# Gated delta-rule attention on eight cores: the chunk levels and the block inverse in 32x32 array tiles instead of 64x64

## The chip, the cores and the metric

One Trainium2 chip, all 8 cores, each with two of the sixteen batch rows and no exchange between cores. The metric is the device time in microseconds of the slowest core for one execution.

## What is computed

Per batch row (256 tokens, model width 256) a layer norm feeds a gated delta-rule attention with 16 heads of 128 and a small feed-forward part with ternary weights; both are added to the input. Cut to what matters here:

```python
q, k, v = (silu(conv4(xn @ W)) for W in (Wq, Wk, Wv))       # per head, 256 x 128
q, k = l2norm(q) * 128 ** -0.5, l2norm(k)
g = exp(-softplus(xn @ Wfa @ Wfb + dt_bias) * exp(A_log))   # decay per key channel
def step(S, (qt, kt, vt, gt, bt)):
    S = S * gt[:, None]
    delta = (vt - kt @ S) * bt
    S = S + outer(kt, delta)
    return S, qt @ S
o = rmsnorm(o) * norm_w * sigmoid(xn @ Wga @ Wgb)
return x + o @ Wo + ffn(xn)
```

## The kernel before

The scan over 256 tokens is replaced by chunks of 128 tokens (`NC = 4` chunks per core, two for each batch row). Inside a chunk the causal matrices (key times key with decay, `L`, and query times key with decay, `AQ`) are built by levels: at level `h` (1, 2, 4, ... 128) the second half of each block of `2h` tokens meets its first half. `KQ` holds keys and queries scaled by the decay from their half's start, `KL` keys scaled to their half's end; between two levels VectorE (`up`, L1122) rescales `KQ` and GpSimd (`up`, L1430 for the decay `G`, L1438 for `KL`) rescales `KL`. Both are single buffers and each is needed by the matmuls of the next level. VectorE's `masks` then takes a level's products out of PSUM: the key part times a mask times -beta into `L` (L1138), the query part by a predicated copy into `AQc` (L1142). The scaled masks `mb` come from GpSimd (L1461).

The inverse of the unit triangular matrix I - L is built by doubling, `T = T + T L T`, for blocks of 2, 4, 8, 16, 32 and 64. One doubling at `h` is a matmul stage `inv_m` (L448), a copy of its product to `M` by ScalarE (L844), a matmul stage `inv_t` (L464), and an addition into `Tm` by VectorE (L1169); a VectorE transpose (L1173) makes `Tt` from `Tm`. Doublings up to 32 work on 64-token blocks; `inv_m64` and `inv_t64` join two of them to a chunk of 128, ScalarE copies the blocks into `Tx` (L851, L862), and `solve_0`, `solve_x`, `solve_1` and `output` (L491, L498, L506, L514 to L516) use it.

All small matmuls take 64-token blocks: `chunk_halves()` lists 4 chunks times 2 halves, so a stage is 8 fp32 matmuls; the trace keeps two records (and two weight loads) for each, so 16 records. For `inv_m` and `inv_t` these stand in two 64x64 tiles of the array, for the levels, the diagonal (L392) and the norm sums (L385, L532) in two tiles of 128 rows by 64 columns.

The order on every engine is written out by hand in `step(a, b, c, d, e, p)`: while head `a` goes through the levels, head `b` before it goes through inverse, solve and output, `c` after it through projections and convolutions, `d` (two before) gets its norms and is scaled, `e` (two after) has its gate projected and weights split. PE's order in a steady step:

```python
for h in LEVELS[1:]:
    if b: inv_m(b, 1 - p, h)
    ...level(a, h), at h = 2 out_norms(d), at h = 4 spread(d) ...
    if b: inv_t(b, h)
    dense(fill[h][1])     # a projection of c or the gate of b
```

then `m64`, `lv64`, `t64`, `lv128`, `solve_0`, `v_turn`, norms and diagonal of `c`, `solve_x`, level 1 of `c`, `solve_1`, `proj_g`, `output`. GpSimd's order in a step is: small columns, `up(a, 2)`, masks, `scales(d)` (`rr`, L1469), `up(a, 4)`, masks, `up(a, 8)`, `gate_sum` of `c` (L1443), `norms(a)` (`nh`, L1454), `up(a, 16)`, `up(a, 32)`, the weight split of `e` (L1475), `up(a, 64)`, `up(c, 1)`, masks of `c`, `out_squares(b)` (L1448). Step 0 also holds the feed-forward part, step 15 and the tail behind it hold the output projections of the heads (L685).

Of the kernel before, what the change touches and what calls it, by code (L numbers as in the profile page):

```python
# [9 lines left out]
U32 = mybir.dt.uint32  # L10
# [4 lines left out]
P = 128  # L15
# [15 lines left out]
LEVELS = (1, 2, 4, 8, 16, 32)  # L31
NLEV = len(LEVELS)

# [11 lines left out]
K_ID64 = K_ID + P  # L45
K_SM = K_ID64 + H
K_OSC = K_SM + NLEV * SB
# [24 lines left out]
def constants():  # L72
# [4 lines left out]
    c[i, K_ID64 + i % H] = 1  # L77
    for n, h in enumerate(LEVELS):
        for j in range(SB):
            t = (j // h) * 2 * h + h + j % h  # L80
            c[:, K_SM + SB * n + j] = (i % H // (2 * h) == t // (2 * h)) & (i % (2 * h) < h)
# [7 lines left out]
def build(nc, x_d, wh_d, wgb_d, sm_d, wfg_d, wb_d, wo_d, nw_d, wup_d, wgt_d, wdn_d, const_d, out_d):  # L89

    ctx = ExitStack()
    with ctx:
# [44 lines left out]
        def free_slots(h0, n):  # L137
# [29 lines left out]
        mb = sb("mb", [P, NLEV, NC, SB])  # L167
# [6 lines left out]
        AQc = sb("AQc", [P, NC, H])  # L174
# [3 lines left out]
        Tm = sb("Tm", [P, NC, H])  # L178
        Tt = sb("Tt", [P, NC, H])
        M = sb("M", [P, NC, H])  # L180
# [26 lines left out]
                    "ksq_ok", "kodd_ok", "v_norm", "q64_ok", "aq_ok", "ax_ok",  # L207
# [12 lines left out]
            "levels_mm": [f"lv{h}_mm" for h in (*LEVELS, 64, 128)],  # L220
            "inverse_m_ok": [f"m{h}_ok" for h in LEVELS[1:]],
            "inverse_m_mm": [f"m{h}_mm" for h in LEVELS[1:]],
# [127 lines left out]
        def _(pe):  # L350
# [29 lines left out]
            def key_norms(u):  # L380


                now(pe, u, "ksq_ok", "cv3_q")
                for c, t0, rows in chunk_halves():
                    last = mm(bY[rows, (NC + c) * H:(NC + c) * H + SUMS], ksq[:, t0:t0 + H], const(K_ONES, SUMS), start=True, stop=True)  # L385
                last.then_inc(S["ssk_mm"], 1)

            def diagonal(u):

                now(pe, u, "silu_k", "silu_q", "cv3_q")  # L390
                for c, t0, rows in chunk_halves():
                    last = mm(bY[rows, c * H:(c + 1) * H], kq[:, 0, t0:t0 + H], kq[:, 1, t0:t0 + H], start=True, stop=True)  # L392
# [13 lines left out]
            def level(u, h):  # L406
# [13 lines left out]
                for c, t0, rows in chunk_halves():  # L420
# [3 lines left out]
                last.then_inc(S[f"lv{h}_mm"], 1)  # L424

# [9 lines left out]
            def level128(u):  # L435

                now(pe, u, "kq128", "kl128", "ev32")
# [5 lines left out]
            def inv_m(u, p, h):  # L443
# [3 lines left out]
                for c, _, rows in chunk_halves():  # L447
                    last = mm(bM[rows, c * H:(c + 1) * H], L[p][rows, LEVELS.index(h), c, :], Tm[rows, c, :],  # L448
                              start=True, stop=True)
                last.then_inc(S[f"m{h}_mm"], 1)  # L450

            def inv_t(u, h):
# [5 lines left out]
                if h == 32 and u.h == 0:  # L458
                    pe.wait_ge(S["res_ok"], 2)
                if h == 32:  # L460
                    before(pe, u, "og_ok")
                for c, _, rows in chunk_halves():
                    if h < 32 or rows.start == 0:
                        last = mm(bT[rows, c * H:(c + 1) * H], Tt[rows, c, :], M[rows, c, :], start=True, stop=True)  # L464
                    if h == 32:
                        last = mm(bS[rows, c * H:(c + 1) * H], M[rows, c, :], Tt[rows, c, :], start=True, stop=True)  # L466
                last.then_inc(S[f"t{h}_mm"], 1)

            def inv_m64(u, p):

                constant_wait(pe)
                now(pe, u, "k64_ok", "s32_ok")
                for c in range(NC):
                    last = mm(bM[64:128, c * 64:(c + 1) * 64], LT64[p][0:64, c, :], Tm[0:64, c, :],  # L474
# [1129 lines left out]
```

## Time and profile before

| | us |
|---|---|
| median of 3 runs (545.2 to 546.42) | 545.65 |
| the profiled execution, own time | 545.28 |
| its span, slowest core (core 5) | 543.4 |
| spans of the eight cores | 539.0 to 543.4 |
| busy in the span: PE / PE weight load | 499.0 / 393.8 |
| busy in the span: DVE / ACT / POOL | 395.9 / 340.0 / 326.4 |

Names in the profile: PE is TensorE's matmuls, PEld its weight loads, DVE VectorE, ACT ScalarE, POOL GpSimd. A row of the timeline gives start and duration in us of one instruction or of a merged run of like ones (x16), with the idle time before it and who ended it in square brackets. Matmuls are pipelined: each record of a run lasts 0.2 us or more and overlaps the next.

### The profile page before, as it was taken

Reading aid. Unit: us, or ns where it says so; the run is one execution under the profiler, and the core shown is the slowest. Engines: PE = TensorE matmul, PEld = TensorE weight load, DVE = VectorE, ACT = ScalarE, POOL = GpSimd, SP = SyncE. Lnnn points to the kernel's source line nnn. Section 1 sums busy time; section 2 is a strip of 40 time slices with the busy share of each in tenths; the row PEclk is TensorE's granted clock in tenths of the full one; section 3 lists DMA queues with packets and bytes.
Section 4 is the critical chain, followed back from the end, with each engine's and each line's share of the span. In section 5 each row is a group of like instructions: output and inputs, shape, how many; then the busy total and the mean of one; then the engine's idle time right before and its main releaser. Section 6 shows DMA issues by size and latency. Waiting matters only on the chain.

```text
span 543.4 us, 17471 instructions; the slowest of 8 cores (539.0 to 543.4 us)
## 1 busy us (share of the span) xinstructions
PE 499.0 (92%) x6738; PEld 393.8 (72%) x6738; DVE 395.9 (73%) x901; ACT 340.0 (63%) x701; POOL 326.4 (60%) x438
## 2 busy tenths in 40 slices
PE   1966687999999999999999999999999999999995
PEld 1555576777777777777777777777777777777774
DVE  5997775978787878787878787878787878643212
ACT  2455474677777777777777777777777776514120
POOL 2157594767676767676767676767676766551101
PEclk9988798999999999999999999999999999999999
DMA  7910001010101010101010101010101000000001
GB/s 233 310 41 2 0 2 35 7 37 7 36 8 36 8 36 6 38 7 35 8 36 7 37 6 37 8 35 8 37 6 36 7 3 8 1 2 6 1 2 40
DMA packets 6417, 16.51 MB, mean 30 GB/s; under 512 B 960, under 2 KB 3136, under 8 KB 5824
## 3 DMA queue, kind: packets, MB, share of 16 engines
q1 hardware_dynamic: 6336, 15.39, 9.0%
q8 instruction: 55, 0.90, 0.7%
q14 instruction: 26, 0.21, 0.1%
HBM read 14.86 MB, written 0.52 MB: 28 GB/s over the span
## 4 chain that ended last, share of the span: by engine, by line
PE 78%; issue 9%; DVE 7%; DMA 3%; POOL 2%; SPq 1%; ACT 0%; POOLq 0%; DVEq 0%; ACTq 0%
PE bank L422 10%; PE bank L448 9%; PE bank L464 8%; PE bank L356 7%; PE bank L358 4%; PE bank L357 4%; PE bank L439 3%; PE bank L526 3%; DMA slots<-wdn_dram 3%; PE bank L685 3%; PE bank L539 3%; PE bank L466 2%; PE bank L514 2%; PE bank L431 2%; PE bank L474 2%
## 5 line engine op out<-in xcount | busy, mean ns | idle before, releaser
L1430 POOL TENSOR_TENSOR G<-G 128x256 f32<-128x256 f32 (+2 forms) x96 | 66.3, 691 | 82.3 <-PE bank L422 58.9
L1086 DVE SCALAR_TENSOR_TENSOR acc<-bank,sm,acc 128x510 f32<-128x510 f32 x144 | 106.4, 739 | 12.3 <-ACT acc L778 11.1
L1122 DVE TENSOR_TENSOR KQ<-KQ,G 128x512 f32<-128x512 f32 (+1 forms) x112 | 77.0, 688 | 32.7 <-PE bank L431 20.6
L1438 POOL TENSOR_TENSOR KL<-KL,G 128x256 f32<-128x256 f32 x96 | 69.7, 726 | 5.0 <-PE bank L431 5.0
L448 PEld LDWEIGHTS bank<-Tm,L 64*64 64x64 f32 x1280 | 43.9, 134 | 33.3 <-issue 31.7
L844 ACT ACTIVATE M<-bank 128x256 f32<-128x256 f32 x80 | 30.3, 379 | 57.5 <-PE bank L448 57.1
L1461 POOL TENSOR_TENSOR mb<-cst,b2n 128x128 f32<-128x128 f32 x96 | 48.8, 527 | 19.5 <-DVE b2n L1109 19.5
L464 PE MATMUL bank<-M,Tt 64*64 64x64 f32 x1152 | 59.6, 224 | 0.2 <-issue 0.2
L422 PE MATMUL bank<-KQ,KL 128*64 128x64 f32 x1280 | 55.3, 229 | 2.8 <-POOL KL L1438 1.7
L1448 POOL TENSOR_TENSOR osq<-osq,qsq 128x512 f32<-128x512 f32 x16 | 20.6, 1285 | 61.6 <-ACT osq L909 61.6
L448 PE MATMUL bank<-Tm,L 64*64 64x64 f32 x1280 | 54.5, 224 | 1.0
L422 PEld LDWEIGHTS bank<-KQ,KL 128*64 128x64 f32 x1280 | 44.3, 138 | 14.4 <-issue 10.3
L464 PEld LDWEIGHTS bank<-M,Tt 64*64 64x64 f32 x1152 | 47.2, 134 | 8.6 <-issue 3.7
L356 PE MATMUL bank<-xh,whi 128*128 128x512 f32 x96 | 48.2, 502 | 1.6 <-DVE acc L1086 1.6
L1169 DVE TENSOR_TENSOR Tm<-bank,Tm 128x128 f32<-128x128 f32 (+1 forms) x80 | 23.0, 287 | 33.1 <-PE bank L464 23.0
L778 ACT ACTIVATE acc<-bank,sm 128x512 f32<-128x512 f32 x48 | 33.0, 687 | 19.3 <-issue 15.4
L357 PE MATMUL bank<-xl,whi 128*128 128x512 f32 x96 | 38.7, 403 | 0.0
L1475 POOL TENSOR_TENSOR wlo<-wraw,whi 128x896 fp32r<-128x896 f32 x16 | 33.8, 2110 | 7.8 <-ACT whi L915 7.8
L358 PE MATMUL bank<-xh,wlo 128*128 128x512 f32 x96 | 38.3, 398 | 0.0
L896 ACT ACTIVATE U<-bank,b 128x128 f32<-128x128 f32 x64 | 20.0, 364 | 25.6 <-PE bank L506 20.5
L685 PE MATMUL bank<-wo,OG 128*128 128x256 f32 x128 | 34.9, 396 | 0.8 <-DVE OG L1200 0.8
L1142 DVE COPY_PREDICATED AQc<-cst,bank 128x128 f32<-128x128 uint32 x96 | 31.9, 332 | 0.0
(154 smaller groups left out, 1196.1 us busy)
## 6 DMA issues: line engine op xcount, KB each, us to landing
wraw<-wh_dram SPq DMA_DIRECT2D x16, 448.0 KB, 3.4
wo<-wo_dram SPq DMA_DIRECT2D x1, 2048.0 KB, 20.4
slots<-wup_dram SPq DMA_DIRECT2D x1, 1024.0 KB, 10.5
slots<-wgt_dram SPq DMA_DIRECT2D x1, 1024.0 KB, 13.3
slots<-wdn_dram SPq DMA_DIRECT2D x1, 1024.0 KB, 15.8
wgb<-wgb_dram SPq DMA_DIRECT2D x16, 64.0 KB, 1.8
xt<-x_dram SPq DMA_DIRECT2D x1, 512.0 KB, 4.6
out_dram<-xt SPq DMA_DIRECT2D x2, 256.0 KB, 2.1
```

The source lines that it names most:

```text
L356: mm(bnk[:, :], whi[p][:, cols], hi, start=first, stop=False)
L357: mm(bnk[:, :], whi[p][:, cols], lo, start=False, stop=False)
L358: return mm(bnk[:, :], wlo[p][:, cols], hi, start=False, stop=last)
L422: last = mm(bnk[rows, c * H:(c + 1) * H].rearrange("p (k n h) -> p k n h", k=2, h=h), left[:, t0:t0 + H], right, start=True, stop=True)
L448: last = mm(bM[rows, c * H:(c + 1) * H], L[p][rows, LEVELS.index(h), c, :], Tm[rows, c, :], start=True, stop=True)
L464: last = mm(bT[rows, c * H:(c + 1) * H], Tt[rows, c, :], M[rows, c, :], start=True, stop=True)
L685: last = mm(out_cols(out_bank, c), OG[:, u.h, c * P:(c + 1) * P], wo[:, u.h, :], start=(u.h == 0 and c % 2 == 0), stop=(u.h == HEADS - 1 a ...
L1086: STT(a, s, sm[:, c0 + 3 - j:c0 + 4 - j], a, ALU.mult, ALU.add).then_inc(S[f"cv{j}_{n}"], 1)
L1122: TT2(o, o, g, ALU.mult).then_inc(S[f"kq{2 * h}"], 1)
L1430: GT(G[2 * h][:, :].unsqueeze(2), g2[:, :, 0, :], g2[:, :, 1, :], ALU.mult)
L1438: GT(o, s, g, ALU.mult).then_inc(S[f"kl{2 * h}"], 1)
L1461: last = GT(mb[:, n, :, :], const(K_SM + SB * n, SB).unsqueeze(1).to_broadcast([P, NC, SB]), b2n[:, :].unsqueeze(2).to_broadcast([P, NC, S ...
```

## The change

The small matmuls go from 64-token to 32-token blocks, and from two array tiles to four.

- `quarters()` takes the place of `chunk_halves()` in levels 1 to 16, in `inv_m` and `inv_t` up to 16, in the diagonal and in both norm sums: 16 matmuls instead of 8 (32 records), each with 32 weight columns, and with 32 moving columns where there were 64 (the norm sums move 4). The tiles are 32x32 (inverse) or 128x32 (levels, sums).
- `L`, `Tm`, `Tt`, `M`, `AQc` and the masks hold 32 columns per chunk instead of 64 (masks 16 instead of 32), so the instructions of VectorE, ScalarE and GpSimd on them have half as many elements. Level 32 leaves the list: five masked levels, five scaled masks.
- Level 32 is a join like level 64: `level32` on PE (8 matmuls, 128x32 tiles, 64 moving columns), `masks32` on VectorE (two multiplications into `LT32`), `level32` on ScalarE (two copies into `AQ`).
- The doubling at 32 joins two 32-blocks: `inv_m32` (8 matmuls) and `inv_t32` (12, as before), in 32x32 tiles. VectorE copies the products out: one copy to the new `Tm64`, two to `Tx`. The transpose at 16 becomes four transposes, straight into `Tx`.
- ScalarE's `whole_chunks` (two copies of 256 elements behind `m64`) goes; `half_chunks` (two copies of 128 elements into `Tm64`) comes in behind `M` of 32; `queries` is four copies instead of two.
- ScalarE's order behind `M` of 32 changes from `silu k, key_squares, gate2, silu q, ..., inv_m64, whole_chunks, inv_t64` to `half_chunks, silu k, silu q, inv_m64, level32, gate2, key_squares, ..., inv_t64`.

```diff
-LEVELS = (1, 2, 4, 8, 16, 32)
+LEVELS = (1, 2, 4, 8, 16)
+INVERSE = (2, 4, 8, 16, 32)
+BHALF = SB // 2
...
-        mb = sb("mb", [P, NLEV, NC, SB])
+        mb = sb("mb", [P, NLEV, NC, BHALF])
-        L = [sb(f"L{p}", [P, NLEV, NC, H]) for p in range(2)]
+        L = [sb(f"L{p}", [P, NLEV, NC, SB]) for p in range(2)]
+        LT32 = [sb(f"LT32_{p}", [P, NC, SB]) for p in range(2)]
...
+        def quarters():
+            return [(c, c * P + q * SB, slice(q * SB, (q + 1) * SB)) for c in range(NC) for q in range(P // SB)]
+        def joins():
+            return [(c, c * P + s * H, slice(s * H, s * H + SB), slice(s * H + SB, (s + 1) * H)) for c in range(NC) for s in range(2)]
...
             def level(u, h):
-                for c, t0, rows in chunk_halves():
-                    right = halves(KQ[:, :, t0:t0 + H], h)[:, :, :, 1, :]
-                    last = mm(bnk[rows, c * H:(c + 1) * H].rearrange("p (k n h) -> p k n h", k=2, h=h),
-                              left[:, t0:t0 + H], right, start=True, stop=True)
+                for c, t0, rows in quarters():
+                    right = halves(KQ[:, :, t0:t0 + SB], h)[:, :, :, 1, :]
+                    last = mm(bnk[rows, c * SB:(c + 1) * SB].rearrange("p (k n h) -> p k n h", k=2, h=h),
+                              left[:, t0:t0 + SB], right, start=True, stop=True)
+            def level32(u):
+                now(pe, u, "kq32", "kl32", "ev8")
+                for c, t0, first_rows, _ in joins():
+                    last = mm(bA[first_rows, c * H:(c + 1) * H].rearrange("p (k h) -> p k h", k=2),
+                              KL[:, t0:t0 + SB], KQ[:, :, t0 + SB:t0 + H], start=True, stop=True)
...
             def level128(u):
-                now(pe, u, "kq128", "kl128", "ev32")
+                now(pe, u, "kq128", "kl128", "ev32", "q32_ok")
...
+            def inv_m32(u, p):
+                now(pe, u, "ev32", "t16_ok")
+                for c, _, first_rows, second_rows in joins():
+                    last = mm(bM[second_rows, c * SB:(c + 1) * SB], LT32[p][first_rows, c, :], Tm[first_rows, c, :],
+                              start=True, stop=True)
+            def inv_t32(u):
+                now(pe, u, "m32_ok", "s16_ok")
+                before(pe, u, "og_ok")
+                for c, _, first_rows, second_rows in joins():
+                    whole = Tx[second_rows, c, second_rows]
+                    if first_rows.start == 0:
+                        mm(bT[second_rows, c * SB:(c + 1) * SB], whole, M[second_rows, c, :], start=True, stop=True)
+                    last = mm(bS[first_rows, c * SB:(c + 1) * SB], M[second_rows, c, :], whole, start=True, stop=True)
             def inv_m64(u, p):
-                now(pe, u, "k64_ok", "s32_ok")
+                now(pe, u, "k64_ok", "t32_ok", "tm_ok")
...
+            def masks32(u, p):
+                now(ve, u, "lv32_mm", "b2_ok")
+                older(ve, u, "m32_mm")
+                for _, _, r, _ in joins()[0:2]:
+                    last = TT2(LT32[p][r, :, :], bA[r, 0:NC * H].rearrange("p (c k s) -> p c k s", c=NC, k=2)[:, :, 0, :],
+                               b2n[r, :].unsqueeze(2).to_broadcast([SB, NC, SB]), ALU.mult)
+                last.then_inc(S["ev32"], 1)
...
-                if h < 32:
-                    now(ve, u, f"t{h}_ok")
+                now(ve, u, f"t{h}_ok")
+                if h < 16:
                     nc.vector.transpose(Tt[:, :, :], Tm[:, :, :]).then_inc(S[f"s{h}_ok"], 1)
                 else:
-                    cols = halves(Tt[:, :, :], h)[:, :, :, 1, :]
-                    TT2(cols, halves(bS[:, 0:NC * H].rearrange("p (c s) -> p c s", c=NC), h)[:, :, :, 1, :], cols, ALU.add)\
-                        .then_inc(S[f"s{h}_ok"], 1)
+                    before(ve, u, "u1_mm")
+                    for _, _, r in quarters()[0:P // SB]:
+                        last = nc.vector.transpose(Tx[r, :, r], Tm[r, :, :])
+                    last.then_inc(S["s16_ok"], 1)
+            def inv_t32(u):
+                now(ve, u, "t32_mm")
+                before(ve, u, "m64_mm")
+                nc.vector.tensor_copy(Tm64[SB:H, :, 0:SB], bT[SB:H, 0:NC * SB].rearrange("p (c s) -> p c s", c=NC))\
+                    .then_inc(S["t32_ok"], 1)
+                for _, _, r, t in joins()[0:2]:
+                    last = nc.vector.tensor_copy(Tx[r, :, t], bS[r, 0:NC * SB].rearrange("p (c s) -> p c s", c=NC))
+                last.then_inc(S["s32_ok"], 1)
```

## Rows read from the trace of the kernel before

**Rows 1.** The page: the chain that ended last, share of the span by engine.
```profile
PE 78%; issue 9%; DVE 7%; DMA 3%; POOL 2%; SPq 1%; ACT 0%; POOLq 0%; DVEq 0%; ACTq 0%
```

**Rows 2.** One step: length, then busy us of PE, PEld, DVE, ACT, POOL.
```profile
281.10:308.20 27.10, 26.70 (x402) 21.09 (x401) 21.74 (x52) 20.04 (x41) 19.00 (x26) 1.00 0.07 22
```

**Rows 3.** Timeline of PE: first stage (`m2`) of steps 1, 8 and 15.
```profile
91.86 0.68 PE L448 MATMUL bank<-Tm,L 64*64 64x64 f32 x16
...
281.11 0.68 PE L448 MATMUL bank<-Tm,L 64*64 64x64 f32 x16
...
471.44 0.68 PE L448 MATMUL bank<-Tm,L 64*64 64x64 f32 x16
```

**Rows 4.** Timeline of PE inside `inv_t` at 32, where two lines alternate.
```profile
269.79 0.24 PE L464 MATMUL bank<-M,Tt 64*64 64x64 f32 x1
269.80 0.27 PE L466 MATMUL bank<-Tt,M 64*64 64x64 f32 x1
...
270.04 0.22 PE L464 MATMUL bank<-M,Tt 64*64 64x64 f32 x1
...
270.51 0.22 PE L464 MATMUL bank<-M,Tt 64*64 64x64 f32 x1
```

**Rows 5.** Timeline of PE: 128-column records in `output`; `m64` in one tile.
```profile
280.13 0.39 PE L516 MATMUL bank<-AQ,U 128*128 128x128 f32 x2
...
280.80 0.39 PE L516 MATMUL bank<-AQ,U 128*128 128x128 f32 x2
...
298.78 0.68 PE L474 MATMUL bank<-Tm,LT 64*64 64x64 f32 x8
```

**Rows 6.** Groups of that step, forms apart: busy us, mean ns of one.
```profile
L1461 POOL TENSOR_TENSOR mb<-cst,b2n 128x128 f32<-128x128 f32 x6 | 3.1, 536 | 1.1 <-DVE b2n L1109 1.1
...
L844 ACT ACTIVATE M<-bank 128x256 f32<-128x256 f32 x5 | 1.9, 378 | 1.8 <-PE bank L448 1.8
L1173 DVE STREAM_TRANSPOSE Tt<-Tm 128x256 f32<-128x256 f32 x4 | 1.8, 445 | 0.1
...
L870 ACT ACTIVATE AQ<-bank 64x128 f32<-64x128 f32 x2 | 0.5, 266 | 0.0
```

**Rows 7.** Timeline of POOL in that step.
```profile
281.89 1.29 POOL L1448 TENSOR_TENSOR osq<-osq,qsq 128x512 f32<-128x512 f32 x1 [2.06 <-ACT osq L909]
...
284.28 0.74 POOL L1438 TENSOR_TENSOR KL<-KL,G 128x256 f32<-128x256 f32 x1
284.98 0.76 POOL L1461 TENSOR_TENSOR mb<-cst,b2n 128x128 f32<-128x128 f32 x2
285.70 1.02 POOL L1469 TENSOR_TENSOR rr<-st,cst 128x4 f32<-128x4 f32 x1
...
291.22 0.24 POOL L1430 TENSOR_TENSOR G<-G 128x32 f32<-128x32 f32 x1 [2.43 <-PE bank L422]
...
292.51 1.27 POOL L1443 TENSOR_TENSOR gbuf<-gbuf,grel 128x512 f32<-128x512 f32 x1
293.75 1.01 POOL L1454 TENSOR_TENSOR nh<-ssk,cst 128x4 f32<-128x4 f32 x1
...
294.91 0.62 POOL L1438 TENSOR_TENSOR KL<-KL,G 128x256 f32<-128x256 f32 x1
...
296.99 0.70 POOL L1430 TENSOR_TENSOR G<-G 128x8 f32<-128x8 f32 x1 [1.00 <-PE bank L422]
...
298.23 2.09 POOL L1475 TENSOR_TENSOR wlo<-wraw,whi 128x896 fp32r<-128x896 f32 x1
```

**Rows 8.** Timeline of PE: the spread, levels 32 and 128, `solve_x`.
```profile
287.34 1.05 PE L539 MATMUL bank<-cst,rr 128*128 128x128 f32 x8
...
296.21 0.69 PE L422 MATMUL bank<-KQ,KL 128*64 128x64 f32 x16
...
300.96 1.10 PE L439 MATMUL bank<-KQ,KL 128*128 128x256 f32 x4 [0.31 <-DVE KQ L1122]
...
303.96 0.71 PE L498 MATMUL bank<-U,AX 128*128 128x128 f32 x4
```

More of the change, by code:

```diff
@@ L44 @@
 K_ID = 0
[L45 to L47 removed]
+K_IDB = K_ID + P
+K_SM = K_IDB + SB
+K_OSC = K_SM + NLEV * BHALF
 K_HALF = K_OSC + H
@@ L390, in diagonal @@
                 now(pe, u, "silu_k", "silu_q", "cv3_q")
-                for c, t0, rows in chunk_halves():
-                    last = mm(bY[rows, c * H:(c + 1) * H], kq[:, 0, t0:t0 + H], kq[:, 1, t0:t0 + H], start=True, stop=True)
+                for c, t0, rows in quarters():
+                    last = mm(bY[rows, c * SB:(c + 1) * SB], kq[:, 0, t0:t0 + SB], kq[:, 1, t0:t0 + SB], start=True, stop=True)
                 last.then_inc(S["diag_mm"], 1)
@@ L446, in inv_m @@
                 now(pe, u, f"ev{h}", f"t{h // 2}_ok")
-                for c, _, rows in chunk_halves():
-                    last = mm(bM[rows, c * H:(c + 1) * H], L[p][rows, LEVELS.index(h), c, :], Tm[rows, c, :],
+                for c, _, rows in quarters():
+                    last = mm(bM[rows, c * SB:(c + 1) * SB], L[p][rows, LEVELS.index(h), c, :], Tm[rows, c, :],
                               start=True, stop=True)
@@ L530, in out_norms @@
                 now(pe, u, "os_ok", "og_raw")
-                for c, t0, rows in chunk_halves():
-                    last = mm(bS[rows, c * H:c * H + SUMS], osq[:, t0:t0 + H], const(K_OSC, SUMS), start=True, stop=True)
+                for c, t0, rows in quarters():
+                    last = mm(bS[rows, c * H:c * H + SUMS], osq[:, t0:t0 + SB], const(K_OSC, SUMS), start=True, stop=True)
                 last.then_inc(S["st_mm"], 1)
@@ L843, in inv_m, with half_chunks, level32 @@
                 now(act, u, f"m{h}_mm")
[L844 to L851 removed]
+                A(M[:, :, :], bM[:, 0:NC * SB].rearrange("p (c s) -> p c s", c=NC), ACT.Copy).then_inc(S[f"m{h}_ok"], 1)
+            def half_chunks(u):
+                now(act, u, "t16_ok")
+                before(act, u, "m64_mm")
+                for q in range(2):
+                    r = slice(q * SB, (q + 1) * SB)
+                    last = A(Tm64[r, :, r], Tm[r, :, :], ACT.Copy)
+                last.then_inc(S["tm_ok"], 1)
+            def level32(u, p):
+                now(act, u, "ev32")
+                older(act, u, "o_mm")
+                if u.h < 2:
+                    act.wait_ge(S["zeros_ok"], 1)
+                for _, _, r, t in joins()[0:2]:
+                    last = A(AQ[p][r, :, t], bA[r, 0:NC * H].rearrange("p (c k s) -> p c k s", c=NC, k=2)[:, :, 1, :], ACT.Copy)
+                last.then_inc(S["q32_ok"], 1)
             def inv_m64(u):
@@ L956, in step @@
                 if c:
-                    silu(c, "q")
+                    key_squares(c)
                 spare(a.h, 32)
@@ L1220, in step @@
                     if b:
-                        inv_t(b, h)
-                    masks(a, p, h)
+                        inv_t32(b) if h == 32 else inv_t(b, h)
+                    masks32(a, p) if h == 32 else masks(a, p, h)
                     spare(a.h, h)
@@ L1393, in _ @@
             b, d = pipeline(step)
-            for h in LEVELS[1:]:
+            for h in INVERSE:
                 if h == 2:
                     out_norms(d)
-                inv_t(b, h)
+                inv_t32(b) if h == 32 else inv_t(b, h)
                 if h == 4:
```

120 lines of the change are left out of this document (57 added, 63 removed).

## The prediction

> **What bounds the kernel now.** Read first the chain that ended last: PE holds 78% of it, and issue, which here is mostly PE changing from one shape of matmul to another, 9% [rows 1]. Then the busy time of one step: PE works 26.70 of 27.10 us, VectorE 21.74, ScalarE 20.04, GpSimd 19.00 [rows 2]. So PE is the bound, but the others are at 70 to 80% of the same step, each in an order written by hand with waits into the others: PE can't get much shorter before it meets them. The timeline gives the period: `m2` of step 1 starts at 91.86, of step 15 at 471.44, so 14 steps take 27.11 us each [rows 3]; these steps are 380 of 543 us, and the argument is about one of them.
>
> **What a small stage costs.** A stage of 16 records is 0.68 us from its first start to its last end [rows 3]. Two rows say what its length is made of. `m64` has 8 records in one tile and takes the same 0.68 [rows 5]: 16 records in two tiles cost what 8 in one tile cost, so the tiles run beside each other and the turns in one tile count. Inside `inv_t` at 32 the two lines alternate over two tiles: their first records start 0.01 us apart, and from 270.04 to 270.51 one tile takes 8 turns, 0.059 us each [rows 4]. With 128 columns six records take 280.80 - 280.13, so 0.112 us each [rows 5]. Twice the columns for 0.053 more: a turn is a fixed 0.006 plus 0.053 per 64 columns, and with 32 columns it should be 0.032. This is an estimate, a straight line drawn through two points to a third outside them.
>
> **The change on PE.** A stage of 32 records in four tiles is again 8 turns, if four tiles run as two do: it saves 7 x 0.027 = 0.19 and a little at its end, 0.2 us of about 0.61 from start to next start. Such stages in a step: levels 1 to 16 (5), `m2` to `m32` (5), `t2` to `t16` (4), two norm sums and the diagonal (3), so 17 x 0.2 = 3.4 us. Level 32 keeps 64 moving columns: nothing. `inv_t` at 32 has 24 records; before, 16 of them share one tile (16 turns x 0.059 = 0.94), now they lie in three (8 turns x 0.032, or 16 if the two tiles that share rows don't overlap): 0.4 to 0.6 less, I take 0.5. PE's step would be 27.1 - 3.9 = 23.2 us.
>
> Bounds on the stage: from below four issues 0.01 apart make a turn of 0.04 at most, hardly other than 0.032. From above, the turn doesn't shrink with the columns, or only two tiles work at a time (16 x 0.032 = 0.51): the stage stays at 0.46 to 0.51 between first and last start. Further out, issue itself is the limit; the mean spacing in today's stages is (0.68 - 0.22)/15 = 0.031 us, and 32 records at that would be 0.95. I take the straight line, as the two lines of [rows 4] start 0.01 apart, much nearer than 0.031.
>
> The Trainium skill (TensorE: Matmul & The Clock Gate, section "Wait — 56ns, not 53.3ns?") says that matmuls never start less than about 25 ns apart however few their columns; by it a stage would be 32 x 0.025 = 0.8 us and the step 17 x 0.34 = 5.8 longer. The starts 0.01 apart in [rows 4] speak against it between tiles; the same page's section "The mechanism" has tiles a few ns apart. Its case is in the rivals.
>
> **The change on the others.** A copy of `M` falls from 0.38 (256 elements) to about 0.27, the price of ScalarE's copy of 128 elements [rows 6]. ScalarE gets two more copies for level 32, two more in `queries`, and two short for two long ones at the chunks: by 0.27 to 0.3 each it gains 0.5 and loses 0.5 to 0.7; I take nothing. VectorE: transposes of 256 elements cost 0.445 [rows 6]; three shrink (to some 0.31), the fourth becomes four (1.2, between 4 x 0.25 and 4 x 0.445); the masks halve and lose a level, against two multiplications for level 32 and three copies. Net some 0.9 less of 21.7, bounds 0 and 1.5. The added VectorE and ScalarE work lies between `t16` and `m64`; there it has v's projection and level 32 as cover, and if it hasn't, `m64` waits by some tenths. GpSimd: 6 scaled masks of 0.54 [rows 6] become 5 of half size, so about 1.5 less, but most of it where GpSimd waits anyway. The four extra transposes queue in front of masks 16 and q's last convolution; who waits are `t32` (`s16_ok`) and silu of q, both with more than 0.5 us to spare.
>
> **Where PE's saving meets another wait.** Take the step that starts with `m2` at 281.11 and count how much earlier than before things come.
> (a) GpSimd starts its squares at 281.89 behind the last output, and this start doesn't move within the step. Behind it come squares, small columns, `up` at 2, masks and `rr`, ending at 285.70 + 1.02 = 286.72 [rows 7], almost without a pause. Half masks save 0.25, an earlier level 2 saves 0.1. `rr` ends at about 286.4; PE's spread at 287.34 [rows 8] would come 1.2 earlier by PE's own sum (6 small stages before it), but its weights need `rr`: with 0.3 from `rr` to the first matmul it starts at 286.7. So -0.6; 0.6 of the saving is a wait.
> (b) From there `t4`, `m8` and level 8 save 0.2 each: the end of level 8 is 1.2 earlier.
> (c) GpSimd starts at 291.22 on that end (idle 2.43 before it). From then it works without pause, `up` 8, `gate_sum`, `nh`, `up` 16, to 294.91 + 0.62 = 295.53 [rows 7]. Level 32 started at 296.21 [rows 8], 0.6 later than `KL` allowed. So level 32 can come 1.2 + 0.6 - 0.1 = 1.7 earlier, and PE's own sum from (b) gives the same 1.7.
> (d) From level 32 GpSimd has 0.70 + 0.61, the weight split of 2.09 and `KL` for 128 [rows 7] before level 128 at 300.96 [rows 8]: the same 4.75 us, whatever PE does. Level 128 is 1.6 to 1.7 earlier.
> (e) From level 128 to `solve_x` 3.0 us [rows 8] go by ScalarE's order (convolution tap, `AQ`, `U`, `AX`), whose lengths stay; from `solve_x` to the next `m2` the solve, `proj_g` and the output, no stage of 32 columns. So all of it, and the next step, comes 1.6 earlier.
> A step is 27.1 - 1.6 = 25.5 us; PE then idles or waits 2.3 of it, nearly all on GpSimd and ScalarE. The last 0.1 I take off for small waits of `t8` and `t16` on `M`.
>
> **The sum.** Steps 1 to 14: 14 x 1.6 = 22.4. Step 15 has output matmuls between all stages, which cover the waits: 14 stages x 0.2 = 2.8 and `t32` 0.5, less 0.4 for (a): 2.9. The tail behind it, covered likewise: 10 stages and `t32` less the first, hidden by a wait: 2.3. The start: 0.4 for step 0's three sums and level 1. Together 28.0 us. The profiled execution took 545.28, so 517.3; it is 0.37 under the median of the runs, so I forecast 517.6 us.
>
> **The rivals.**
> 1. *Issue becomes the bound* (slower). If records can't follow each other faster than today's mean of 0.031 us, 17 stages are 0.5 longer, 8.5 a step; PE bounds it and 15.5 steps' worth is 130 us: 677 us. For it: no stage of today has a lower mean. Against: `m64` with half the records is no shorter, and the 0.01 between tiles [rows 4, 5]. It decides from a mean spacing of 0.016 on, where the stage is as long as today; a little above, at 0.02, it is 17 x 0.15 = 2.6 a step and 586. Chance 0.11. By the skill's 25 ns it would be 16 x 5.8 = 93 us more, some 638; I count this in the same 0.11.
> 2. *Four tiles are no faster than two* (a turn doesn't shrink, or pairs run in turn). The stages stay; `t32`, with fewer turns in its fullest tile, still gives 0.4: 16 x 0.4 = 6, so 539 us, to 546 if a pair-wise stage is 0.05 longer (17 x 0.05 cancels it). Chance 0.09, of which 0.04 within 0.2% of now.
> 3. *The others hold PE harder*: the new order on ScalarE and the four transposes make `m64` or `u0` late by 0.5 to 0.8 us, or (c)'s slack isn't there. A step saves 0.5 to 1.0: 545.3 - 5.6 - 14 x 0.5 (or 1.0) = 533 down to 526. Chance 0.17.
> 4. *The others hold PE less*: GpSimd's instructions get faster when they don't share time with VectorE (its `KL` of 256 elements takes 1.13 and 0.62 in [rows 7]), and the step saves 2.3 to 3.9: 508 down to 485. Chance 0.08.
> 5. The forecast, 17 stages shorter and a step of 25.2 to 25.9 us: 512 to 523. Chance 0.55.
>
> **How the numbers follow.** Faster by over 0.2% (what a measurement of this kernel can tell from no change) are cases 5, 3, 4 and the faster half of 2: 0.85. Within 0.2% 0.04, slower 0.11. The range takes 5, 3, most of 4 and the faster half of 2: 502 to 540.
>
> **What would show it.** Right: a 32-record stage of about 0.5 us from first start to last end; steps 25.5 apart; `rr` as the one that ends PE's wait before the spread; PE idle before level 128 of 0.5 or more, ended by `KL`; GpSimd's wait before `up` at 8 much shorter than 2.43. Wrong: a stage of 0.68 or longer; steps under 24.5 (then the waits of (a) to (d) don't bind) or a PE wait before `m64` that I haven't put in.

## The result, and the profile after

The changed kernel takes 580.94 us (median of 4 runs, 576.82 to 587.94) where the kernel before, run beside it, takes 545.42 (544.88 to 546.42). The ratio is 1.0624, with a 95% interval from 1.0536 to 1.0711: 6% slower, where 517.6 us was forecast. The profiled execution of the changed kernel is the 587.94 one, which is disturbed and stays out of the ratio; where a cause is judged, cores of other runs stand beside it.

The page of the changed kernel: span, busy time of each engine, the granted clock in 40 slices, and the queue that brings the instructions.

```profile
span 586.1 us, 25808 instructions; the slowest of 8 cores (568.4 to 586.1 us)
...
PE 487.0 (83%) x10834; PEld 367.9 (63%) x10834; DVE 403.0 (69%) x966; ACT 340.4 (58%) x765; POOL 305.7 (52%) x422
...
PEclk9989879797969598798889796959698987999999
...
q8 instruction: 87, 1.43, 1.0%
```

The same row of the page of the kernel before:

```profile
PEclk9988798999999999999999999999999999999999
```

PE's busy share has fallen from 92% to 83%, and the row of the clock has dips to 5 to 8 all through the middle, where before it was 9 from the eighth slice on.

The stretches from the first `m2` of step 1 to that of step 15, and from there to the end: first the kernel before, then the changed one (length, busy us of PE, PEld, DVE, ACT, POOL, then the granted clock).

```profile
91.86:471.44 379.58, 372.50 (x5565) 293.61 (x5564) 306.10 (x732) 278.53 (x573) 263.02 (x364) 1.00 0.07 19
471.44:543.44 72.00, 65.01 (x713) 49.92 (x712) 21.12 (x55) 15.42 (x41) 17.17 (x23) 1.00 0.03 10
```

```profile
90.56:520.78 430.22, 369.54 (x9133) 276.35 (x9132) 312.99 (x787) 279.31 (x630) 245.11 (x349) 0.86 0.06 18
520.78:586.14 65.36, 58.14 (x1081) 43.59 (x1080) 21.25 (x63) 14.68 (x45) 16.52 (x22) 1.00 0.03 11
```

The whole loss is in steps 1 to 14: 430.22 for 379.58, so 30.73 us a step for 27.11 [rows 3]. The end, where output matmuls lie between the stages and the clock is 1.00, is 6.6 us shorter, and the start 1.3.

The stages themselves are what was forecast. Timeline of PE in the changed kernel, against [rows 3]: start, us, engine, line, tiles, count.

```profile
90.56 0.45 PE L468 MATMUL bank<-Tm,L 32*32 32x32 f32 x32
...
304.28 0.45 PE L468 MATMUL bank<-Tm,L 32*32 32x32 f32 x32
304.66 0.50 PE L368 MATMUL bank<-xh,whi 128*128 128x512 f32 x1
...
520.78 0.45 PE L468 MATMUL bank<-Tm,L 32*32 32x32 f32 x32
```

32 records last 0.45 us where 16 lasted 0.68, and the next stage starts 0.38 us behind their first. What a step of PE's work costs is best read where nothing disturbs it. In the kernel that differs from the changed one only by a later weight split (experiment 3), core 4 has steps at full clock. The first row is step 1, which has some 40 records fewer than the others (in the kernel before it is short too: 25.31 us busy where the next step has 26.65); the second is step 12:

```profile
86.01:112.91 26.90, 22.45 (x616) 16.04 (x615) 24.26 (x58) 18.92 (x45) 16.10 (x24) 1.00 0.08 24
399.60:427.11 27.51, 23.22 (x657) 17.07 (x656) 22.78 (x56) 20.10 (x46) 17.55 (x25) 1.00 0.08 23
```

PE's work in an ordinary step has gone from 26.7 us [rows 2] to 23.2. So the 14 steps divide as follows. Work at full clock: 22.45 + 13 x 23.22 = 324.3, for 372.5 before, so 48.2 less. PE idle: 430.22 - 369.54 = 60.7, for 7.1 before, so 53.6 more. What is left of the busy time, 369.54 - 324.3 = 45.2 us, is the same work run at the lower clock. The row bounds it: a mean clock of 0.86 is 0.28 of 430.22, or 120 us, at 1.2 instead of 2.4 GHz, and that can cost 60 at most. -48 + 54 + 45 = +51. The work did get shorter by nearly what was forecast, and two losses of about that size came on top.

**Where PE waits.** The waits of PE in these 14 steps of the changed kernel: us in total, times, longest.

```profile
PE bank L508 <- DVE Tm L1239: 18.4, 9, 2.8
PE bank L468 <- DVE Tm L1224: 7.0, 13, 0.9
PE bank L479 <- issue: 6.5, 5, 2.2
PE bank L566 <- POOL osq L1514: 5.0, 13, 0.4
PE bank L368 <- DVE acc L1133: 4.3, 9, 0.8
PE bank L434 <- issue: 4.2, 5, 1.1
PE bank L468 <- issue: 4.1, 4, 1.2
```

In the kernel before, the largest in the same stretch is level 128's 3.4 us for `KQ`. Three kinds can be told apart: `m64` (L508), which waits for the copy of `Tm`, 18.4 us in 9 steps of 14; waits marked "issue" (PE waited for nothing that the profile shows) ahead of or inside the small stages, 14.8 in these three rows; and smaller ones for VectorE and GpSimd.

The first kind in the timeline of the changed kernel. In the kernel before, `up` at 32 was through when the split began, at 298.23 [rows 7]; here is its row there, and then the changed kernel.

```profile
296.94 0.69 DVE L1122 TENSOR_TENSOR KQ<-KQ,G 128x512 f32<-128x512 f32 x1
```

```profile
320.43 2.10 POOL L1541 TENSOR_TENSOR wlo<-wraw,whi 128x896 fp32r<-128x896 f32 x1
...
320.68 2.39 DVE L1169 TENSOR_TENSOR KQ<-KQ,G 128x512 f32<-128x512 f32 x1
320.77 0.40 PE L370 MATMUL bank<-xh,wlo 128*128 128x512 f32 x1
...
323.10 0.28 DVE L1239 COPY Tm<-bank 32x128 f32<-32x128 f32 x1
...
323.64 1.08 PE L508 MATMUL bank<-Tm,LT 64*64 64x64 f32 x8 [2.48 <-DVE Tm L1239]
```

`up` at 32 (KQ, 128x512) takes 2.39 us beside the split, where the same line took 0.69 a few us earlier. The copy that `m64` needs stands behind it on VectorE. And `m64` itself then takes 1.08 us for the 0.68 of [rows 5]. The same stretch by windows shows why:

```profile
317.22:320.20 2.98, 2.51 (x67) 1.50 (x59) 2.87 (x10) 2.72 (x6) 2.06 (x5) 1.00 0.11 30
320.20:323.64 3.44, 0.97 (x9) 0.51 (x4) 3.38 (x4) 0.93 (x2) 2.33 (x2) 0.87 0.07 10
323.64:326.75 3.11, 3.11 (x25) 2.54 (x25) 1.79 (x7) 1.93 (x5) 0.64 (x1) 0.50 0.39 136
326.75:329.47 2.72, 2.72 (x10) 2.36 (x10) 1.14 (x4) 1.49 (x5) 0.42 (x1) 0.50 0.03 6
```

PE works 0.97 of 3.44 us in the second window; the granted clock is 0.87 there and 0.50 in the two windows behind it, in which PE works without a pause.

The second kind, in the timeline of PE in the changed kernel, and the queue of instructions around it (the slices are 0.025 us long):

```profile
284.60 0.46 PE L434 MATMUL bank<-KQ,KL 128*32 128x32 f32 x32
285.12 0.44 PE L479 MATMUL bank<-M,Tt 32*32 32x32 f32 x28
287.77 0.25 PE L479 MATMUL bank<-M,Tt 32*32 32x32 f32 x4 [2.21 <-issue]
```

```profile
DMA  0000000000000000000000900000000000000000
GB/s 0 0 0 0 0 0 0 0 0 0 0 0 0 0 0 0 0 0 0 0 0 0 655 0 0 0 0 0 0 0 0 0 0 0 0 0 0 0 0 0
...
q8 instruction: 1, 0.02, 8.6%
```

The stage stops behind its 28th record, in the midst of a series that waits for no semaphore, and goes on 2.21 us later; a packet of 16 KB on the instruction queue had begun at 285.05. The kernel before has 55 such packets and no stop inside a stage; the changed one has 87 packets and 16 stops inside stages, 13.5 us on this core. If PE's matmul and weight-load records are numbered from the first one on, each of the 16 stops stands ahead of record 187 or 188 of a block of 256, and ends 2.2 to 2.9 us after the start of a packet on that queue.

### The profile page after: what moved, and what is told of

It reads as the page before. It is cut to its first block and busy times, and to the rows that moved or that the text cites. A ratio compares the mean times of both kernels' runs of the same rounds, so it can differ in the third digit from the quotient of the medians.

```text
span 586.1 us, 25808 instructions; the slowest of 8 cores (568.4 to 586.1 us)
## 1 busy us (share of the span) xinstructions
PE 487.0 (83%) x10834; PEld 367.9 (63%) x10834; DVE 403.0 (69%) x966; ACT 340.4 (58%) x765; POOL 305.7 (52%) x422
## 5 line engine op out<-in xcount | busy, mean ns | idle before, releaser
L878 ACT ACTIVATE M<-bank 128x128 f32<-128x128 f32 x80 | 21.9, 273 | 69.3 <-PE bank L468 54.7
L468 PEld LDWEIGHTS bank<-Tm,L 32*32 32x32 f32 x2048 | 23.0, 107 | 32.7 <-issue 31.1
L1527 POOL TENSOR_TENSOR mb<-cst,b2n 128x64 f32<-128x64 f32 x80 | 28.7, 373 | 25.6 <-DVE b2n L1156 25.6
L468 PE MATMUL bank<-Tm,L 32*32 32x32 f32 x2048 | 30.0, 194 | 11.2 <-DVE Tm L1224 7.0
L479 PE MATMUL bank<-M,Tt 32*32 32x32 f32 x2048 | 30.9, 195 | 7.2 <-issue 6.5
L434 PE MATMUL bank<-KQ,KL 128*32 128x32 f32 x2048 | 31.6, 200 | 6.0 <-issue 5.2
L1139 DVE TENSOR_TENSOR KQ<-kq,G 128x1024 f32<-128x1024 f32 x16 | 19.7, 1229 | 22.3 <-PE bank L459 22.3
L434 PEld LDWEIGHTS bank<-KQ,KL 128*32 128x32 f32 x2048 | 24.1, 113 | 16.2 <-issue 13.9
L459 PE MATMUL bank<-KQ,KL 128*128 128x256 f32 x64 | 30.9, 635 | 3.7 <-issue 3.0
L1509 POOL TENSOR_TENSOR gbuf<-gbuf,grel 128x512 f32<-128x512 f32 x16 | 25.9, 1619 | 13.8 <-ACT gbuf L828 13.8
## 6 DMA issues: line engine op xcount, KB each, us to landing
slots<-wgt_dram SPq DMA_DIRECT2D x1, 1024.0 KB, 13.5
```

The lines of the kernel that those rows point to most:

```text
L434: last = mm(bnk[rows, c * SB:(c + 1) * SB].rearrange("p (k n h) -> p k n h", k=2, h=h), left[:, t0:t0 + SB], right, start=True, stop=True)
L468: last = mm(bM[rows, c * SB:(c + 1) * SB], L[p][rows, LEVELS.index(h), c, :], Tm[rows, c, :], start=True, stop=True)
```

## The experiments

Times are medians, of 4 runs where a ratio is given, and each ratio is to the kernel before on the same chip (544.7 to 545.12 us). "Time at half clock" is twice the span times (1 - mean granted clock) of a core. "Idle" is PE's idle time between its first and its last matmul. The "mean core" is the mean over the eight cores of the profiled execution.

**1 and 2. The instructions alone, in the kernel before.** The key norm sums (4 columns, the same values written again and again) are issued 5 times in 64-column tiles, or 8 times in 32-column tiles with both norm sums there.

```diff
-                for c, t0, rows in chunk_halves():
+                for c, t0, rows in chunk_halves() * 5:
```

```diff
-                for c, t0, rows in chunk_halves():
-                    last = mm(bY[rows, (NC + c) * H:(NC + c) * H + SUMS], ksq[:, t0:t0 + H], ...
+                for c, t0, rows in quarters() * 8:
+                    last = mm(bY[rows, (NC + c) * H:(NC + c) * H + SUMS], ksq[:, t0:t0 + SB], ...
```

> The kernel before with the stage of key norm sums issued 5 times instead of once (same result each time), in its 64-column tiles: 4 x 0.467 = 1.9 us of array time and 128 PE instructions more per head. All theories: PE was the bound, so 16 x 1.9 = 30 us more, 575 us, no wait inside a stage, the granted clock as before (0.98). It is the control for b_rep32.

> The kernel before with both norm sums in 32-column tiles, the key norm sums issued 8 times: 7 x 0.26 = 1.8 us of array time more, less 0.4 for the two stages, but 64 x 8 = 512 PE instructions in some 2.1 us. Theory code loading (in the changed kernel PE stood still inside stages, always at the same place of a 256-instruction line, 2.2 to 2.8 us after a 16 KB instruction fetch had started): about two line ends fall into the burst, at least one wait of 1 us or more per head inside a stage of equal matmuls, 585 to 600 us. Rival, the small tiles cost nothing but array time: 545.5 + 16 x 1.4 = 568 us and no such wait. Rival, 32-column tiles by themselves lower the granted clock: clock well under 0.95 also where PE doesn't wait.

Measured: 594.73 us (ratio 1.0916, 1.0894 to 1.0939) and 652.91 (1.1996, 1.1963 to 1.2029), both above what was expected. In the second, with 256 records in one series, PE stops inside it. Its waits, and the timeline of one series:

```profile
PE bank L389 <- issue: 42.9, 23, 2.6
```

```profile
93.84 1.34 PE L389 MATMUL bank<-cst,ksq 128*32 128x4 f32 x140
...
97.22 0.73 PE L389 MATMUL bank<-cst,ksq 128*32 128x4 f32 x62 [2.04 <-issue]
```

These are 42.9 us in 23 stops. All 25 stops inside a stage on this core stand ahead of record 188 of a block of 256 and end 2.2 to 2.9 us after the start of a packet, so they come from supplying instructions and not from the tiles (32 such records alone, experiment 8, have no stop). Packets on the instruction queue count it too: 55, 59, 63 and 87 packets for 17471, 18495 (experiment 8), 19519 and 25663 instructions, so 4 packets for each 1,024 and 256 instructions a packet. The 80 records of the 64-column run go through without such a stop. The theory had 585 to 600 us, and the stops explain only part of the excess: the run also has 126 us at half clock on the mean core, for 17 in the kernel before.

The 64-column run was meant as a control and gave something else. It is 20 us over its expectation, though PE waits no longer than before (29.5 us idle on the profiled core, 30.3 before). By windows of this run, around the series of 80 records at 299.00:

```profile
296.00:299.00 3.00, 2.69 (x24) 2.21 (x20) 2.53 (x6) 2.66 (x9) 1.57 (x3) 1.00 0.45 143
299.00:301.90 2.90, 2.90 (x97) 2.88 (x96) 1.30 (x2) 1.82 (x7) 1.83 (x2) 1.00 0.05 19
301.90:303.30 1.40, 1.40 (x13) 1.12 (x10) 0.08 (x1) 0.00 (x0) 0.00 (x0) 0.50 0.00 0
303.30:306.00 2.70, 2.70 (x23) 2.21 (x21) 2.51 (x8) 0.58 (x3) 1.20 (x2) 0.63 0.02 6
```

Here the clock falls behind a stretch in which PE was busy without a pause, with 4-column matmuls: 63 us at half clock on the mean core, for 17 in the kernel before.

**3. The collision.** GpSimd's weight split stands behind `up` at 64 instead of ahead of it.

```diff
-                if e:
-                    split(e, p)
                 if c and a.h == 0:
                     gate_sum(c)
                 up(a, 64)
+                if e:
+                    split(e, p)
```

> The changed kernel with GpSimd's weight split (2.1 us) moved behind its up at 64. Theory shared port: VectorE's up at 32 took 2.4 instead of 0.7 us in most steps because it ran beside the split; moved, it is 0.7 to 0.9 in all steps, PE's waits before m64 (18 us in the profile) are gone, and 10 to 20 us come back: 560 to 570 us; the code waits inside stages stay. Rival, the split has nothing to do with it: up at 32 stays at 2.4 and the time at 580.

559.88 us (1.0274, 1.0247 to 1.0301): with one instruction moved, 21 us of the 35.5 lost come back between the medians, 19 by the ratios. `up` of 512 elements is overlapped by the split in 8 steps of the changed kernel (2.39 to 2.40 us in 7 of them) and in none here. `m64` still waits 6.7 us in 10 steps.

Most of the gain is clock, not waiting. On the mean core the span falls from 575.2 to 551.4 us: PE's idle time only from 84.1 to 79.0, its busy time, for the same matmuls, from 477.6 to 459.2, and its time at half clock from 113 to 63. One reason why the idle time hardly falls is that the split meets another VectorE instruction in its new place, the one that adds the identity to level 1 of `L` (L1214; L1158 in the kernel before). It takes 1.90 to 1.93 us in 13 steps here (mean 1.61) and 0.34 on the mean in the changed kernel, and `solve_1` (L540) now waits for `R`, 3.7 us in 7 steps.

```profile
L1214 DVE TENSOR_TENSOR Tt<-L,cst 128x128 f32<-128x128 f32 x16 | 25.7, 1606 | 0.0
```

So the collision is in part moved and not removed, and a place for the split that meets no VectorE instruction wasn't tried.

**4. The same with the norm sums back in 64 columns**, for fewer instructions.

```diff
-                for c, t0, rows in quarters():
+                for c, t0, rows in chunk_halves():
```

> a_late with both norm sums back in 64-column tiles: 0.4 us more array time, 64 PE instructions less of 1386 per head. Theory code loading: array time isn't what bounds, so this costs nothing or gains 0 to 8 us against a_late, and fewer waits inside stages. Rival, PE's array time is the bound: 16 x 0.4 = 6 us slower than a_late.

564.7 us (559.67 to 568.41), too spread for a ratio: inconclusive for the time. The trace has 11 stops inside stages, 8.0 us, for 17 and 13.1 in experiment 3, and the time at half clock of the mean core is the same (64 and 63 us): fewer stops alone brought nothing that shows.

**5 and 6. Which way the collision hurts.** On VectorE, the two copies of `inv_t32` go ahead of `up` at 32; once with the split late, once with it where the change has it.

```diff
                 for h in INVERSE:
+                    if b and h == 32:
+                        inv_t32(b)
                     up(a, h)
...
-                    if b:
-                        inv_t32(b) if h == 32 else inv_t(b, h)
+                    if b and h < 32:
+                        inv_t(b, h)
```

> The changed kernel with the weight split behind `up` at 64, and on VectorE the two copies of inv_t32 put ahead of `up` at 32. In the run with the split late alone (559.9 us) the first matmul of m64 (L508) waited for the Tm copy of L1239, in the step at 103 us by 0.77 us, with `up` at 32 (0.68) between the end of t32 and the copies. Theory (PE's step is bound by this wait, and each wait lets the clock fall): m64's wait nearly goes, 0.3 to 0.5 us a step and some clock with it: 548 to 556 us. Rival (level 64 and 128 are held by `up` all the same): 558 to 563 us.

> The changed kernel with only VectorE's order changed (the copies of inv_t32 ahead of `up` at 32); GpSimd's weight split stays where the change has it. Theory (the split makes `up` at 32 take 2.4 us, and the harm comes through m64, which is queued behind it on VectorE): m64 no longer waits for it, the time is near that of the late split, 555 to 568 us. Rival (the harm comes through KQ for level 64, which needs `up` itself): 575 to 585 us as the changed kernel.

559.79 us (1.028, 1.0224 to 1.0336) and 579.26 (1.0611, 1.0575 to 1.0646): nothing gained by either, my theory failed in both and the rival held. With the split where the change has it, the wait moved by one stage (experiment 6):

```profile
PE bank L451 <- DVE KQ L1169: 13.3, 14, 1.6
```

Level 64 (L451) needs what the slow `up` writes, so the queue behind it was only the first place in which it hurt, and this order of VectorE doesn't mend it. Beside experiment 3 this run says something of the clock too. Its PE is idle for as long (79.3 us on the mean core, for 79.0) and runs the same matmuls, yet it has 114 us at half clock, for 63. So the sum of the waits doesn't set the clock here; where they lie and how long each one is makes a difference of 51 us at half clock.

**7. Dense work put in.** In the kernel with the split late, v's first three projection matmuls of 512 columns are issued a second time, ahead of its second three (they write the same sums again).

```diff
                     elif what and c:
+                        if what == "v1":
+                            proj(c, "v", 0, 1 - p)
-                        proj(c, what[0], int(what[1]), 1 - p)
+                        proj(c, what[0], int(what[1]), 1 - p, what == "v0")
```

> The changed kernel with the weight split late, and v's first projection matmuls issued a second time ahead of its second ones, so 3 dense matmuls of 512 columns (1.28 us of PE) more in a step, placed where PE waited before m64. They cover 0.4 to 0.6 us of that wait. Theory (the granted clock falls where TensorE waits or works thinly, and dense work holds it up): time at half clock falls from 78 us on the slowest core to under 50, and the added 15 x 0.8 = 12 us are paid back: 550 to 562 us. Rival (the clock falls for another reason): half clock stays near 80 us and the time is 568 to 575 us.

552.46 us (1.0149, 1.0081 to 1.0216). More work on the busiest engine made it 7.4 us faster (6.8 by the ratios). Cores view, medians of the two dies, of experiment 3 and then of this one:

```profile
die 0 (median of its cores): 549.5 us, clock 0.946
die 1 (median of its cores): 551.1 us, clock 0.943
```

```profile
die 0 (median of its cores): 544.3 us, clock 0.972
die 1 (median of its cores): 546.0 us, clock 0.973
```

Time at half clock halves, from 63 to 32 us on the mean core, while PE's idle time hardly moves (79 to 75). PE's busy time falls by 2.0 us although it has 45 matmuls more to run.

**8. The price of a stage alone.** The kernel before with only its two norm sums in 32-column tiles.

```diff
-                for c, t0, rows in chunk_halves():
-                    last = mm(bS[rows, c * H:c * H + SUMS], osq[:, t0:t0 + H], const(K_OSC, SUMS), ...
+                for c, t0, rows in quarters():
+                    last = mm(bS[rows, c * H:c * H + SUMS], osq[:, t0:t0 + SB], const(K_OSC, SUMS), ...
```

> The kernel before with only its two norm sums in 32-column tiles (32 records for 16, twice a step); all else as before. Theory (the stage price of the prediction, 0.2 us each, and PE's sum the bound): 31 x 0.2 = 6 us less, 538 to 541 us. Rival (two more fetches of instructions a step's worth of 64 records, and stalls in them, or a lower clock): 544 to 552 us.

540.18 us (0.993, 0.9909 to 0.9952): 4.5 us less, where 6 were expected, so 0.15 us for each of 31 stages (their starts are 0.37 us from the next stage's, 0.49 before). It has no stop inside a stage and 16.5 us at half clock, as before. Timeline of its PE, against the 0.64 us of the same sums in the kernel before:

```profile
272.61 0.44 PE L389 MATMUL bank<-cst,ksq 128*32 128x4 f32 x32
272.98 0.69 PE L396 MATMUL bank<-kq 128*64 128x64 f32 x16
```

It is the fastest kernel of this study, 0.7% under the one before and 7% under the changed one.

**9. The control of 7**, the same duplicates in the kernel before (the diff is that of 7).

> The kernel before with v's first projection matmuls issued a second time ahead of its second ones: 3 dense matmuls of 512 columns more in a step. The control of the same edit in the changed kernel, which made that 7 us faster (559.9 to 552.5). Theory (before is bound by PE's work at full clock, with 10 to 20 us at half clock, so dense work has nothing to give back): 15 x 1.2 to 1.3 = 18 to 20 us longer, 562 to 565 us. Rival (the duplicate is cheap in itself, hidden or overlapped, so its gain in the changed kernel says nothing of the clock): 545 to 555 us.

552.38 us (1.0138, 1.0115 to 1.016): 7.5 us slower, where the same edit made the kernel of experiment 3 7.4 faster. The time lies in the range of the rival and not of the theory, because I had priced three such matmuls too high, at 1.2 to 1.3 us. On the mean core PE's busy time grows by 9.9 us for 45 matmuls, 0.22 each, and its idle time falls by 1.2. So the duplicates are not free, and time at half clock stays at 17 us. What turns the sign of the edit between the two kernels is the half clock, 63 to 32 us there and 17 to 17 here.

**10. The control of 3**, the late split in the kernel before (the diff is that of 3).

> The kernel before with GpSimd's weight split moved behind `up` at 64, as in the run that made the changed kernel 21 us faster. Theory (before has no collision of `up` at 32 with the split, but its level 128 waits for KL behind the split): nothing or a small gain, 541 to 546 us. Rival (the late split is worth the same in any kernel, so it isn't the collision that the change brought): 525 to 535 us.

553.03 us (1.0155, 1.0137 to 1.0173): 8.2 us slower, which neither theory expected. A collision was made here that wasn't there. VectorE's L1158 lies beside the split and takes 1.87 us; in the kernel before it stands at 301.23 with 0.43. GpSimd's `up` at 1, behind the split, is slow too, 1.87 us for 0.84:

```profile
303.09 2.08 POOL L1475 TENSOR_TENSOR wlo<-wraw,whi 128x896 fp32r<-128x896 f32 x1
303.58 1.87 DVE L1158 TENSOR_TENSOR Tt<-L,cst 128x256 f32<-128x256 f32 x1 [0.22 <-ACT Tx L862]
...
305.88 1.87 POOL L1438 TENSOR_TENSOR KL<-kq,G 128x256 f32<-128x256 f32 x1
```

`R` stands behind L1158 on VectorE, and `solve_1` then waits for it (4.9 us in 13 steps, none in the list of before). On the mean core PE's idle time grows by 5.8 us and its busy time by 3.2. The same meeting costs experiment 3 part of its gain.

**11 and 12. Put together.** The split late, the norm sums in 64 columns and the output norms behind `t2` on PE and VectorE; then with the duplicates of 7 too.

```diff
-                    if d and h == 2:
-                        out_norms(d)
...
                     if b:
                         inv_t32(b) if h == 32 else inv_t(b, h)
+                    if d and h == 2:
+                        out_norms(d)
                     dense(fill[h][1])
```

> The changed kernel with the split late, both norm sums back in 64-column tiles (1,024 instructions of PE fewer, 83 fetches for 87) and the output norms behind t2 on PE and VectorE, where PE waited 0.46 us a step for GpSimd's squares. Theory (waits and fetches cost their own length and clock with it): 15 x 0.3 of waits and some 5 us of fetch stalls less, 5 us of longer norm stages more, and some clock back: 545 to 556 us. Rival (a wait only moves on to the next one): 558 to 565 us.

> The three edits together on the changed kernel: weight split late, norm sums in 64 columns with the output norms behind t2 (556.3 us with these), and v's first projection matmuls issued twice. The same dense work gave 7.4 us in the kernel with the split late alone (64 us at half clock on the mean core), and cost 7.5 us in the kernel before (16 us at half clock). Theory (what it gives back is time at half clock, of which this kernel has 43 us on the mean core): less than 7 us is given back, half clock falls under 25 us, 550 to 555 us. Rival (it fills a wait before m64 and the clock has no part in it): the same 7 us as before, 548 to 550 us, with half clock near 40. In neither does it beat the kernel before.

556.32 us (1.0194, 1.0153 to 1.0235), then 548.06 (1.0065, 1.0042 to 1.0087). The duplicates give 8.3 us between the medians (7.0 by the ratios, 3.6 on the mean core), as the rival had it, and half clock falls from 43 to 27 us, as the theory nearly had it; PE's idle time falls too, from 73 to 64. So here they fill waits and hold the clock, and the run can't divide the two. Of the 35.5 us lost some 32 are back, and the kernel is still 3.2 us behind the one before.

## Why the prediction was wrong

The forecast had a step of 25.5 us, 23.2 of work and 2.3 of waits, with the loss by a lower clock put at nothing. Measured were 30.73: 23.2 of work (324.3 / 14), 4.3 of waits (60.7 / 14) and 3.2 by the lower clock (45.2 / 14). So the term for the work held; the waits were priced too low by 2.0 us a step, and the clock, at 3.2 the larger miss, had no term.

**A turn of 0.032 us, a stage 0.2 us shorter: right.** Stages start 0.38 us apart for some 0.61, 0.45 long for 0.68. The norm sums, which move 4 columns as before, save 0.12 to 0.15 (experiment 8). Rival 2 is out. So is rival 1: 32 records in less than 0.38 us are at most 0.012 apart. The 25 ns of the Trainium skill (TensorE: Matmul & The Clock Gate, section "Wait — 56ns, not 53.3ns?") doesn't hold across the four tiles of these stages.

**PE's sum of 23.2 us a step: right in size.** The 3.9 us taken off 26.7 of work leave 22.8, and 23.2 was measured at full clock, so 3.5 were saved. The prices on the other engines were near as well. Groups of the changed kernel against [rows 6]:

```profile
L1527 POOL TENSOR_TENSOR mb<-cst,b2n 128x64 f32<-128x64 f32 x80 | 28.7, 373 | 25.6 <-DVE b2n L1156 25.6
L878 ACT ACTIVATE M<-bank 128x128 f32<-128x128 f32 x80 | 21.9, 273 | 69.3 <-PE bank L468 54.7 <-PE bank L486 13.8
L1232 DVE STREAM_TRANSPOSE Tx<-Tm 32x128 f32<-32x128 f32 x64 | 19.4, 303 | 1.2
L1228 DVE STREAM_TRANSPOSE Tt<-Tm 128x128 f32<-128x128 f32 x48 | 15.0, 312 | 1.7
```

**The start, step 15 and the tail, 5.6 us less: right in kind**, 7.9 measured (6.6 + 1.3). There output matmuls cover the waits, and the clock is 1.00.

**"The added VectorE and ScalarE work between t16 and m64 has cover, if not m64 waits by some tenths": wrong, and the first step that failed.** `m64` waits 18.4 us in 9 steps, up to 2.8. The place was named (rival 3), the price was not: I priced `up` at 32 at its usual length, and the change moved it onto the split. In the kernel before they missed each other by little: VectorE's `up` began with POOL's own `G` at 32, 1.3 us ahead of the split at 298.23 [rows 7]. In the changed kernel it stands behind a convolution on VectorE and begins 0.25 us after the split. I followed GpSimd's order past the split but never laid the two engines' rows beside each other. Moving the split (experiment 3) brings 19 to 21 us back. On the mean core it is 24, of which 5 are idle time of PE and 18 busy time, by the higher clock.

**(a) to (d), 2.3 us of wait a step, 25.5 us in all: wrong.** In step 12 of experiment 3, at full clock and with `up` at 32 clear of the split, PE idles 27.51 - 23.22 = 4.3 us. Such a step is 0.4 longer than one of before (27.11), so even without a loss of clock the 14 steps would have saved nothing, where 22.4 us were forecast. The waits I named are not the ones that bind: `rr` doesn't end a wait before the spread in the 14 steps' list, and level 128 waits for `KL` in two steps only, 0.2 us, not 0.5 or more. In their place stand many small ones: `m4` to `m16` for `Tm` (7.0 us in 13 steps), the output norms for `osq`, the projection for `acc`. As I read it, the stages came closer than the chain behind each of them on VectorE allows (mask, convolution, add, transpose); no run shortened that chain to show it. I had only followed GpSimd and taken the other two engines by their sums.

**Instruction supply: a term that wasn't in the sum.** The program goes from 17471 to 25808 instructions, nearly all of the added ones PE's. The page of before shows 55 packets on the instruction queue and I gave them no price. The Trainium skill (Runtime: NRT & Kernel Launch, section "Instruction fetch mechanics") has the sequencer fetch blocks of 256 instructions ahead, the cost mostly hidden; block size and packets agree, but the cost isn't hidden behind short matmuls: experiment 2 has 42.9 us of stops, the changed kernel 13.5.

**The clock: the other term that wasn't.** Every row that I had read of the steps before has 1.00 [rows 2], and I took it as a property of the chip rather than of that schedule. The changed kernel is at 0.86 in its steps, worth about 45 us. Its cause is shown only in part. Falls follow PE's waits (the windows at 320 us); long series of 4-column matmuls without any wait bring them too (experiment 1); dense matmuls put in hold it up (experiment 7 against 9). Of the 96 us more at half clock on the mean core than before (113 for 17), 50 go with the place of the split alone, as experiment 3 changes no matmul. How the other 46 divide between the remaining waits and the thinner stages wasn't separated.

Rival 3 was nearest in mechanism, but its price (at most 1.1 us a step more than the forecast) misses the measured 5.2; no case of mine that I thought likely ended on the slower side through a wait. A rival "others hold PE longer, and the clock follows" would have been worked out from the start of the kernel before, where the clock row has slices of 7 to 9 beside PE slices of 6 to 8.

## What to carry to other kernels

When a change shortens what the bounding engine does without shortening what the others do, price the waits that appear by laying the engines' timelines beside each other at the new times, above all where a long GpSimd instruction could come to lie beside a VectorE one. Count instructions as a resource: stages of many short matmuls in a row can be limited by fetching them. And read the granted clock as part of the schedule: here a PE full of dense work kept 1.00, one with waits and thin matmuls lost it, and the kernel that had lost it gained from more dense work. When a long instruction is moved out of one collision, look for the next one at its new place (experiments 3 and 10). The part that shortened two stages and changed no other engine's order kept its gain (experiment 8).

## What the runs showed of the hardware that was not expected

- A VectorE multiply of 128x512 from two tiles in SBUF takes 0.69 us alone and 2.39 beside a GpSimd subtract of 2.10 us, and an addition of 128x256 takes 1.87 for 0.43 beside it; GpSimd's own multiply takes 1.87 for 0.84 when it lies beside VectorE's 128x1024 multiply.
- One packet of 16 KB on the instruction queue for 256 instructions; PE stops inside a series of short matmuls for up to 2.6 us, always at the same place of such a block, until 2.2 to 2.9 us after the start of a packet.
- 140 records of 4 columns in four tiles took 1.34 us, 0.0096 us each.
- 80 such records in 64-column tiles (2.50 us, no wait) are followed by a granted clock of 0.50.
- With the same matmuls and the same idle time of PE (79 us), one order of the other engines has 63 us at half clock and another 114.
- Three dense matmuls more in a step cost 7.5 us in one kernel and gave 7.4 in another.
